# Rewriting a cross-attention and FFN block without loops, in groups of four token tiles, with 256-column first-layer matmuls

## The chip, the core and the metric

The kernel runs on one core of a Trainium2 chip. The core has a matrix engine (TensorE, "PE" in the profile), three engines for elementwise work (VectorE or "DVE", ScalarE or "ACT", GpSimd or "POOL"), a queue engine that issues transfers (SyncE, "SP"), and 16 DMA engines. The engines run their own instruction lists and meet at semaphores. TensorE writes only PSUM, whose banks hold 512 fp32 columns on 128 partitions; the other engines move results on to SBUF.

The metric is the device time of one execution in microseconds (us). Less is better.

## The reference, cut to what matters

```python
x: (2, 1024, 256)    ctx: (2, 77, 192)    HEADS = 8, DIM_HEAD = 64, FFN width 1024

xn = layernorm(x)                                   # no scale, no shift
q, k, v = xn @ Wq, ctx @ Wk, ctx @ Wv               # 8 heads of 64
attn = softmax(q k^T * 64 ** -0.5)                  # over the 77 context rows
x = x + (attn v) @ Wo + bo

h = layernorm(x)
g = layernorm(h) * gamma + beta                     # the FFN normalizes once more
w1 = (fc1_q - 128) * fc1_scales                     # scales by groups of 128 rows
w2 = (fc2_q - 128) * fc2_scales
x = x + h + 0.5 * (silu(g @ w1 + fc1_bias) @ w2 + fc2_bias)
```

Everything is fp32. A large product is made of three fast fp32r matmuls: each operand is split into an upper part `_hi` (a copy rounded to fp32r) and a lower part `_lo` (what the rounding left out), and hi·hi, hi·lo and lo·hi are summed in PSUM.

## The kernel before, in words

The 2048 tokens are 16 tiles of 128 rows. Two tiles are a unit (`UT = 2`, `W = 256` columns when transposed), so there are eight units, four to a batch.

**Prologue.** The context is transposed and projected to `kT` and `vT`. Wq and K are multiplied into one matrix per batch and head pair (`make_m`, L834: scores become `xn @ M`), V and Wo into another (`make_vw`, L848: the attention output becomes `probs @ VW`, with bo added by a one-row matmul, L862). Both are split into `_hi` on ScalarE and `_lo` on VectorE. The int32 FFN weights are shifted on ScalarE (L462, L483), multiplied by their scales on GpSimd (L309, L358) and split (L473, L488 on ScalarE, L351, L365 on GpSimd). Beta is carried through w1 into the first bias by 32 matmuls of two columns (L946). Batch 0's M, the first scores and all VW come first; batch 1's M last.

**One turn, `step(a)`,** in TensorE's order (L927 to L973): `scores(a,0)`, `scores(a,1)` (24 matmuls of 308 columns, into the two `work` tiles); `fc2(a-2,1)`, the second layer of one tile, 24 matmuls, with the four transposes of `hn` of unit a-1 in its middle; `fc1_pair(a-1,0)` and `(…,1)`; the ten transposes of unit a's probabilities; `fc1_pair` 2 and 3; `attention_out(a,0)`, `(a,1)` (30 matmuls); the four transposes of the next unit's `xn`; `fc2(a-1,0)`. So the second layer of one unit, the first of the next and the attention of the one after it are interleaved. Units 2 to 6 run in hardware loops (`Fori`, L976 and L978) on every engine; the rest is written out.

A pair (`fc1_pair`, L788) is two of the eight hidden blocks: 2 x 6 matmuls of 256 columns into one PSUM bank, `hid[p % 2]`. ScalarE empties it by two Silu activations of 256 columns (L446) and rounds `y` to `y_hi` in one of 512 (L450); GpSimd makes `y_lo` (L345). A bank is refilled when its Silu is done.

VectorE holds, in order: `shift_scores` (maximum L564, subtraction L566), `h_lo` (L585), `invert_sums` (L573, L576), `finish_tile` (L625), `normalize_x` (L526: `xn` of the next unit), `prob_lo` and `x_lo` (L557), `add_attention` with statistics (L597 to L601), `make_hn` and `make_ln` (L604). ScalarE holds the exponentials (L414), `h_hi` (L425, which multiplies by gamma), the copies of L419, and the Silu part; each turn it loads the Silu table early by a one-column activation (L495) and the Exp table before L414. GpSimd holds `normalize` (L317: probabilities times inverse sums), `residual` (L335, L337), `lower_y` (L345) and `rsqrt2` (L323 to L327).

SP issues the inputs at the start (x in three parts, one on ScalarE's queue) and stores each tile when it is finished.

## Time and profile before

| | |
|---|---|
| three executions | 208.28, 213.83, 213.53 us (median 213.53) |
| the profiled execution | 208.28 us, span of its instructions 206.5 us |
| busy share of the span | TensorE 95%, its weight loads 93%, VectorE 69%, GpSimd 56%, ScalarE 54% |
| matmul instructions | 1505 |
| granted TensorE clock, mean | 0.975 |

### The profile page before, as it was taken

To read this page: it belongs to the slowest core of one execution; us is meant where nothing else is said; L and a number is where in the kernel's file an instruction comes from. 1 tells how busy PE (TensorE), PEld (TensorE's weight loads), DVE (VectorE), ACT (ScalarE), POOL (GpSimd) and SP (SyncE) were. 2 spreads that over 40 slices of the span, in tenths; PEclk is the share of its full clock that TensorE was granted. 3 is DMA by queue.
4 is the path that set the end of the run, shared out by engine and by line. 5 is a ranking of instruction groups with operands and counts; after the bars stand their busy time and mean duration, and the time that the engine had idled before them with its cause. 6 is when DMAs were issued, how large, how long until landed. Compare 5 with 4: busy or idle time off the path is not lost.

```text
span 206.5 us, 4222 instructions
## 1 busy us (share of the span) xinstructions
PE 196.1 (95%) x1505; PEld 191.1 (93%) x1505; DVE 143.4 (69%) x286; ACT 110.6 (54%) x195; POOL 115.9 (56%) x111
## 2 busy tenths in 40 slices
PE   5999993999999999999999999999999999998994
PEld 5998873999999899999999999999999999997994
DVE  0487999788996794599459856984788478345341
ACT  2037481565573388348734863585368537840470
POOL 7032893598895767457734762486349543926400
PEclk9999998896799999999999999999999999999999
DMA  6999900000000000000000000000000000000101
GB/s 162 304 402 384 352 24 0 0 3 0 0 3 2 27 25 3 0 25 25 0 0 29 25 0 3 25 25 0 0 25 25 0 2 25 25 3 0 51 3 51
DMA packets 7707, 10.65 MB, mean 52 GB/s; under 512 B 488, under 2 KB 6415, under 8 KB 7567
## 3 DMA queue, kind: packets, MB, share of 16 engines
q1 hardware_dynamic: 7047, 9.69, 14.0%
q10 hardware_dynamic: 648, 0.79, 1.4%
q8 instruction: 8, 0.13, 0.3%
q14 instruction: 4, 0.03, 0.0%
HBM read 8.38 MB, written 2.10 MB: 51 GB/s over the span
## 4 chain that ended last, share of the span: by engine, by line
PE 81%; DVE 10%; POOL 3%; DMA 2%; issue 2%; ACT 1%; DVEq 0%; POOLq 0%
PE hid L799 23%; PE tok L814 14%; PE tok L785 14%; PE work L765 10%; PE work L773 4%; PE work L751 4%; PE tok L990 3%; DVE xn L526 3%; PE hid L946 2%; DMA ctx_sb<-in_ctx 2%; PE hid L840 2%; DVE vw_lo L547 2%; PE tok L831 2%; PE hid L831 1%; DVE probs L566 1%
## 5 line engine op out<-in xcount | busy, mean ns | idle before, releaser
L345 POOL TENSOR_TENSOR y_lo<-q_sb,y_hi 128x512 fp32r<-128x512 f32 x28 | 36.3, 1300 | 9.1 <-ACT y_hi L450 7.6
L799 PE MATMUL hid<-hT_hi,w_hi 128*128 128x256 f32 x128 | 38.2, 298 | 0.3 <-DVE hT_lo L585 0.3
L799 PE MATMUL hid<-hT_lo,w_hi 128*128 128x256 f32 x128 | 36.7, 287 | 0.0
L799 PE MATMUL hid<-hT_hi,w_lo 128*128 128x256 f32 x128 | 36.7, 287 | 0.0
L446 ACT ACTIVATE q_sb<-hid,b_eff 128x256 f32<-128x256 f32 x64 | 26.7, 470 | 10.5 <-PE hid L799 10.5
L317 POOL TENSOR_TENSOR probs<-probs,rsum 128x616 f32<-128x616 f32 x16 | 19.2, 1220 | 20.2 <-DVE rsum L576 20.2
L414 ACT ACTIVATE probs<-probs 128x616 f32<-128x616 f32 x16 | 11.5, 720 | 30.5 <-DVE probs L566 30.4
L814 PE MATMUL tok<-w_hi,y_hi 128*128 128x256 f32 x96 | 27.7, 289 | 0.0
L814 PE MATMUL tok<-w_lo,y_hi 128*128 128x256 f32 x96 | 26.7, 278 | 0.0
L814 PE MATMUL tok<-w_hi,y_lo 128*128 128x256 f32 x96 | 26.7, 278 | 0.0
L799 PEld LDWEIGHTS hid<-hT_hi,w_hi 128*128 128x128 f32 x128 | 25.2, 197 | 0.7 <-DVE hT_lo L585 0.5
L799 PEld LDWEIGHTS hid<-hT_lo,w_hi 128*128 128x128 f32 x128 | 25.1, 196 | 0.0
L799 PEld LDWEIGHTS hid<-hT_hi,w_lo 128*128 128x128 f32 x128 | 25.0, 196 | 0.0
L785 PE MATMUL tok<-vw_hi,pT_hi 128*128 128x256 f32 x80 | 23.1, 289 | 0.0
L785 PE MATMUL tok<-vw_hi,pT_lo 128*128 128x256 f32 x80 | 22.7, 284 | 0.0
L785 PE MATMUL tok<-vw_lo,pT_hi 128*128 128x256 f32 x80 | 22.7, 284 | 0.0
L526 DVE TENSOR_SCALAR xn<-x_sb,mv,rstd 128x256 f32 (+1 forms) x16 | 21.7, 1396 | 0.0
L450 ACT ACTIVATE y_hi<-q_sb 128x512 fp32r<-128x512 f32 x32 | 20.2, 633 | 1.0
L765 PE MATMUL work<-m_hi,xT_hi 128*128 128x308 f32 x64 | 19.6, 307 | 0.0
L765 PE MATMUL work<-m_lo,xT_hi 128*128 128x308 f32 x64 | 19.5, 305 | 0.0
L765 PE MATMUL work<-m_hi,xT_lo 128*128 128x308 f32 x64 | 19.5, 304 | 0.0
L814 PEld LDWEIGHTS tok<-w_lo,y_hi 128*128 128x128 f32 x96 | 18.1, 188 | 0.0
(131 smaller groups left out, 511.4 us busy)
## 6 DMA issues: line engine op xcount, KB each, us to landing
q_sb<-in_L_ffn_fc_q SPq DMA_DIRECT2D x2, 1024.0 KB, 12.7
out_x<-x_sb SPq DMA_DIRECT2D x16, 128.0 KB, 1.7
x_sb<-in_x SPq DMA_DIRECT2D x1, 1536.0 KB, 13.8
w_sb<-in_L_ffn_fc_scales SPq DMA_DIRECT2D x2, 512.0 KB, 12.1
w_sb<-in_L_ffn_fc_scales SPq DMA_DIRECT2D x1, 1024.0 KB, 16.5
wq_sb<-in_L_xattn_Wq SPq DMA_DIRECT2D x1, 512.0 KB, 6.4
wo_sb<-in_L_xattn_Wo SPq DMA_DIRECT2D x1, 512.0 KB, 9.2
wk_sb<-in_L_xattn_Wk ACTq DMA_DIRECT2D x1, 384.0 KB, 4.9
```

The lines of the kernel that those rows point to most:

```text
L317: nc.gpsimd.tensor_tensor(p, p, rsum[:, j, :].unsqueeze(2).to_broadcast([P, HEADS, J]), ALU.mult).then_inc(norm_done, 1)
L345: nc.gpsimd.tensor_tensor(y_lo[:, two, :], y[:, two, :], f32(y_hi[:, two, :]), ALU.subtract).then_inc(y_lo_done, 1)
L414: nc.scalar.activation(probs[:, j, 0:HJ], probs[:, j, 0:HJ], ACT.Exp).then_inc(exp_done, 1)
L446: last = nc.scalar.activation(y[:, m, :], hid[p % 2][:, q * W:(q + 1) * W], ACT.Silu, bias=b1_eff[:, m:m + 1])
L450: nc.scalar.activation(y_hi[:, 2 * p:2 * p + 2, :], y[:, 2 * p:2 * p + 2, :], ACT.Copy).then_inc(y_hi_done, 1)
L526: ins = nc.vector.tensor_scalar(xn[:, j, :], x_sb[:, bass.ds(t, 1), :], mv1[:, bass.ds(t, 1), 0], rstd1[:, bass.ds(t, 1)], ALU.subtract, A ...
L751: ins = nc.tensor.transpose(work[slot][:, c * W + j * P:c * W + (j + 1) * P], src[:, j, c * P:(c + 1) * P], ident[:, :])
L765: ins = mm(o, xt[:, c, j * P:(j + 1) * P], m[:, b, c, h, :], start=n == 0, stop=n == len(steps) - 1)
L773: ins = nc.tensor.transpose(work[PROB_SLOT[j]][:, m * P:(m + 1) * P], probs[:, j, m * P:(m + 1) * P], ident[:, :])
L785: ins = mm(tok[j][:, 0:D], p[:, j, m, :], v[:, b * JC + m, :], start=n == 0, stop=n == len(steps) - 1)
L799: ins = mm(hid[p % 2][:, q * W:(q + 1) * W], w[:, c, m * P:(m + 1) * P], h[:, c, :], start=n == 0, stop=n == len(steps) - 1)
L814: ins = mm(tok[j][:, 0:D], s[:, m, j * P:(j + 1) * P], w[:, m, :], start=n == 0, stop=n == 3 * M - 1)
```

## The change

The program is written anew, without loops, and its unit of FFN work is a quad of four tiles (two units; `QT = 4`, `NF = 4` quads):

- TensorE runs, for quad f with a = 2f + 2: four pieces of the first layer (the pairs of unit 2f), the probability transposes of unit a, four more pieces (the pairs of unit 2f + 1), then attention output of a, scores of a + 1, second layer of two and a half tiles, attention output of a + 1, scores of a + 2, the last tile's second layer, with the h transposes of a and a + 1 between. In the first and the last quad the h transposes of the second unit stand in the middle of the first layer.
- The quads can have 512-column first-layer matmuls; here `quads_in_halves` is all four, so each piece is a pair of hidden blocks of one unit by 256 columns.
- x is transposed as it is. The mean is taken out by centring Wq's rows, and the inverse deviation is the `scale` of the exponential. `normalize_x` is gone.
- ScalarE applies gamma and beta in place in PSUM (`h_hi`: two activations), then makes `hT_hi` in a third; the beta matmuls are gone. The inner residual is one activation per tile (`residual`) from two small factors that GpSimd makes in `rsqrt2`; `make_ln` and GpSimd's L335 are gone.
- The weights are dequantized on VectorE, in halves (`dequantize`), from separate scale buffers, and split in halves.
- bo is split and brought into a spare row of VW by DMA; gamma, beta and b1 arrive by DMA one value to a partition; x comes in four groups, with statistics for a group at a time.
- Batch 1's M stands ahead of unit 1's scores, its VW behind unit 0's attention output.
- PSUM is four banks in the order that the table `order` lists (H0, H1 for transposes of x and h and the first layer; T0, T1 for token rows) and two score tiles. Every wait names its bank's count.
- The last quad's `y_lo` is made on GpSimd as in the others (before: VectorE, L736).

The core of the diff: the new lines and those kept, in its order (GpSimd, ScalarE, VectorE, TensorE); what was taken out is printed with the kernel before.

```diff
+        quads_in_halves = range(NF)
+        def halves(f):
+            return f in quads_in_halves
...
+                def h_hi(a):
+                    r = wait_filled(act, f"HT{a}")
                     for c in range(C):
+                        ins = nc.scalar.activation(r[:, c * W:(c + 1) * W], r[:, c * W:(c + 1) * W], ACT.Identity,
+                                                   bias=beta_sb[:, c:c + 1], scale=gamma_sb[:, c:c + 1])
+                    ins.then_inc(h_done, 1)
+                    act.wait_ge(h_done, a + 1)
+                    cols = slice((a % 2) * W, (a % 2 + 1) * W)
+                    nc.scalar.activation(hT_hi[:, :, cols], r[:, :].rearrange("p (c n) -> p c n", c=C), ACT.Copy).then_inc(h_hi_done, 1)
...
+                normalize(0, 1)
+                lower_w1(0)
+                rsqrt2(0)
+                lower_w1(1)
+                normalize(1, 0)
+                normalize(1, 1)
...
+                for f in range(NF):
+                    a = UT * f + 2
+                    if a < NA:
+                        normalize(a, 0)
+                        normalize(a, 1)
+                    lower_y(f, 0)
+                    lower_y(f, 1)
+                    add_b2(a - 1)
+                    for n in range(2, M):
+                        lower_y(f, n)
+                    if f == 0:
+                        rsqrt1(3)
+                    if a < NA:
+                        rsqrt2(a)
+                        normalize(a + 1, 0)
+                        normalize(a + 1, 1)
+                        add_b2(a)
+                        rsqrt2(a + 1)
...
+                for f in range(NF):
+                    a = UT * f + 2
                     nc.scalar.activation(table_probe[:, :], neg_half[:, 0:1], ACT.Silu)
+                    for n in range(4):
+                        hidden(f, n)
+                    if f in (0, NF - 1):
+                        h_hi(a - 1)
+                    if f == NF - 1:
+                        residual(a - 1)
+                    if a < NA:
+                        prob_hi(a, 0)
+                        prob_hi(a, 1)
+                    if f == 0:
+                        residual(1)
+                    for n in range(4, M):
+                        hidden(f, n)
+                    if a < NA:
+                        nc.scalar.activation(table_probe[:, :], neg_half[:, 0:1], ACT.Exp)
                         x_hi(a + 1)
+                        exponential(a + 1, 0)
+                        exponential(a + 1, 1)
+                        h_hi(a)
+                        residual(a)
+                        prob_hi(a + 1, 0)
+                        prob_hi(a + 1, 1)
+                        if a + 2 < NA:
+                            x_hi(a + 2)
+                            exponential(a + 2, 0)
+                            h_hi(a + 1)
+                            exponential(a + 2, 1)
+                            residual(a + 1)
...
+                dve.wait_ge(q1_in, 16)
+                dve.wait_ge(s1_in, 16 * C)
+                for c in range(C):
+                    dequantize(q1_sb, s1_sb, slice(c, c + 1), w1_done)
...
+                shift_scores(1, 0)
+                shift_scores(1, 1)
                 add_attention(0, 0)
+                invert_sums(1, 0)
                 add_attention(0, 1)
+                invert_sums(1, 1)
+                for n in range(3):
+                    vw_lo_part(1, n)
                 make_hn(0)
+                h_lo(0)
+                prob_lo(1, 0)
+                prob_lo(1, 1)
+                stats1(2)
+                x_lo(2)
...
+                        add_attention(a + 1, 0)
+                        add_attention(a + 1, 1)
+                        if a + 2 < NA:
+                            shift_scores(a + 2, 0)
+                            make_hn(a + 1)
+                            finish_tile(f, 3)
+                            h_lo(a + 1)
+                            shift_scores(a + 2, 1)
+                            invert_sums(a + 2, 0)
+                            invert_sums(a + 2, 1)
...
+                    if halves(f):
+                        h, p = n // (M // 2), n % (M // 2)
+                        if p == 0:
+                            wait_freed(pe, f"HT{UT * f + h}")
+                        r = emptied(name)
                         for q in range(2):
+                            m = 2 * p + q
+                            for i, (wt, ht, c) in enumerate(steps):
+                                ins = mm(r[:, q * W:(q + 1) * W], wt[:, c, m * P:(m + 1) * P], ht[:, c, h * W:(h + 1) * W],
+                                         start=i == 0, stop=i == len(steps) - 1)
...
+                scores(1, 0)
+                scores(1, 1)
+                attention_out(0, 0)
+                attention_out(0, 1)
+                for n in range(3):
+                    make_vw(1, n)
+                h_transposes(0)
+                prob_transposes(1, 0)
+                prob_transposes(1, 1)
+                x_transposes(2)
+                scores(2, 0)
+                attention_out(1, 0)
+                attention_out(1, 1)
+                scores(2, 1)
+                pe.wait_ge(w1_split, C)
+                for f in range(NF):
+                    a = UT * f + 2
+                    for n in range(4):
+                        fc1(f, n)
+                    if f in (0, NF - 1):
+                        h_transposes(a - 1)
+                    if a < NA:
+                        prob_transposes(a, 0)
+                        prob_transposes(a, 1)
+                    for n in range(4, M):
+                        fc1(f, n)
+                    if f == 0:
+                        pe.wait_ge(w2_split, 2)
+                    if a == NA:
+                        for t in range(QT):
+                            fc2(f, t)
+                        continue
+                    x_transposes(a + 1)
+                    attention_out(a, 0)
+                    attention_out(a, 1)
+                    scores(a + 1, 0)
+                    scores(a + 1, 1)
+                    fc2(f, 0)
+                    h_transposes(a)
+                    fc2(f, 1)
+                    fc2(f, 2, range(4))
+                    prob_transposes(a + 1, 0)
+                    prob_transposes(a + 1, 1)
+                    fc2(f, 2, range(4, M))
+                    if a + 2 < NA:
+                        x_transposes(a + 2)
+                    attention_out(a + 1, 0)
+                    attention_out(a + 1, 1)
+                    if a + 2 < NA:
+                        scores(a + 2, 0)
+                        fc2(f, 3)
+                        h_transposes(a + 1)
+                        scores(a + 2, 1)
                     else:
+                        fc2(f, 3)
```

## Rows read from the trace of the kernel before

**Rows 1.** The page's first part: busy time of each engine.
```profile
PE 196.1 (95%) x1505; PEld 191.1 (93%) x1505; DVE 143.4 (69%) x286; ACT 110.6 (54%) x195; POOL 115.9 (56%) x111
```

**Rows 2.** Windows: stretch, then busy time (instructions) by engine, granted clock, DMA.
```profile
34.55:37.66 3.11, 3.11 (x14) 3.08 (x14) 2.47 (x5) 1.25 (x3) 0.00 (x0) 0.50 0.00 0
...
47.90:54.60 6.70, 6.70 (x33) 6.70 (x33) 6.57 (x12) 3.56 (x6) 4.87 (x3) 0.50 0.00 0
...
91.04:111.25 20.21, 20.21 (x170) 20.08 (x169) 14.70 (x28) 12.30 (x23) 11.64 (x12) 1.00 0.04 13
...
192.49:206.50 14.01, 11.37 (x96) 11.18 (x96) 3.90 (x7) 5.62 (x12) 0.76 (x1) 1.00 0.12 39
```

**Rows 3.** Chain of waits: start, microseconds, engine, tile, line; prologue, then one turn.
```profile
6.58 1.02 PE hid L831 x4
...
13.55 0.53 PE tok L840 x4
...
16.01 0.65 PE work L751 x4
...
93.56 2.83 PE hid L799 x24
...
103.98 0.44 PE work L751 x4
...
104.41 2.74 PE tok L814 x24
...
107.15 3.40 PE work L765 x24
```

**Rows 4.** Timeline of TensorE: start, duration, line, operation, tiles; idle time before in brackets.
```profile
21.80 1.89 PE L859 MATMUL hid<-wo_sb,vT 128*128 128x256 f32 x8
...
23.52 0.59 PE L859 MATMUL tok<-wo_sb,vT 128*128 128x256 f32 x2
...
34.55 1.40 PE L840 MATMUL hid<-kT,wqT 128*128 128x154 f32 x4 [3.77 <-DVE vw_lo L547]
...
189.81 0.66 PE L751 MATMUL work<-ident,hn 128*128 128x128 f32 x4 [1.02 <-DVE hn L604]
```

**Rows 5.** Timeline of VectorE, prologue and loop.
```profile
26.81 5.89 DVE L526 TENSOR_SCALAR xn<-x_sb,mv,rstd 128x256 f32<-128x256 f32 x2
...
57.09 0.39 DVE L519 BATCH_NORM_STATS2 bn<-x_sb 128x6 f32<-128x256 f32 x1
...
57.62 0.39 DVE L519 BATCH_NORM_STATS2 bn<-x_sb 128x6 f32<-128x256 f32 x1
...
108.89 0.80 DVE L564 TENSOR_REDUCE smax<-work 128x8 f32<-128x616 f32 x1
...
109.72 0.80 DVE L566 TENSOR_TENSOR probs<-work,smax 128x616 f32<-128x616 f32 x1
```

**Rows 6.** Timeline of ScalarE, one turn of the loop.
```profile
104.45 0.60 ACT L419 ACTIVATE xT_hi<-work 128x512 fp32r<-128x512 f32 x1 [2.44 <-PE work L751]
...
111.73 0.84 ACT L425 ACTIVATE hT_hi<-work,vec_cols 128x256 fp32r<-128x256 f32 x2 [0.46 <-PE work L751]
...
112.46 0.72 ACT L414 ACTIVATE probs<-probs 128x616 f32<-128x616 f32 x1
...
113.19 1.28 ACT L495 ACT_TABLE_LOAD   x1
...
114.49 0.20 ACT L495 ACTIVATE table_probe<-neg_half 128x1 f32<-128x1 f32 x1
...
115.35 0.84 ACT L446 ACTIVATE q_sb<-hid,b_eff 128x256 f32<-128x256 f32 x2 [0.66 <-PE hid L799]
...
116.76 0.82 ACT L446 ACTIVATE q_sb<-hid,b_eff 128x256 f32<-128x256 f32 x2
```

**Rows 7.** Timeline of GpSimd, prologue.
```profile
25.58 2.39 POOL L317 TENSOR_TENSOR probs<-probs,rsum 128x616 f32<-128x616 f32 x2 [0.71 <-DVE rsum L576]
...
28.03 4.53 POOL L351 TENSOR_TENSOR w_lo<-w_sb,w_hi 128x2048 fp32r<-128x2048 f32 x1
```

More of the change, by code:

```diff
@@ L508, in _ @@
-                step(1, first=True)
-                with act.Fori(2, LAST) as a:
-                    step(a)
-                step(LAST, last=True)
-                h_hi(LAST, slot=1, last=True)
-                for p in range(HP):
-                    hidden(LAST, p)
+                for c in range(C):
+                    act.wait_ge(w1_done, c + 1)
+                    nc.scalar.activation(w1_hi[:, c, :], w1_sb[:, c, :], ACT.Copy).then_inc(w1_hi_done, 1)
+                exponential(1, 0)
@@ new lines, in _ @@
+                exponential(1, 1)
+                for n in range(3):
+                    vw_hi_part(1, n)
+                act.wait_ge(vec_in, 16 * 3)
+                h_hi(0)
+                residual(0)
+                prob_hi(1, 0)
+                prob_hi(1, 1)
+                x_hi(2)
+                for n in range(2):
+                    half = slice(n * M // 2, (n + 1) * M // 2)
+                    act.wait_ge(w2_done, n + 1)
+                    nc.scalar.activation(w2_hi[:, half, :], w2_sb[:, half, :], ACT.Copy).then_inc(w2_hi_done, 1)
@@ L743, in _, with emptied, fill @@
                 mm = nc.tensor.matmul
-                def transposes(slot, src, use):
-                    if not (isinstance(use, int) and use < 2):
-                        pe.wait_ge(work_freed, use - 1)
+                def emptied(name):
+                    bank, n = place[name]
+                    if n:
+                        pe.wait_ge(freed[bank], n)
+                    return ps[bank]
+                def fill(name, ins):
+                    ins.then_inc(filled[place[name][0]], 1)
@@ new lines, in warm, with project @@
+                def warm(n):
+                    for _ in range(n):
+                        mm(scores_ps[1][:, 0:P], ident[:, :], ident[:, :], start=True, stop=True)
+                def project(what, n, weight):
+                    r = emptied(f"{what}{n}")
+                    for q in range(2):
+                        k = 2 * n + q
+                        for i in range(2):
+                            ins = mm(r[:, q * BJ:(q + 1) * BJ], weight[:, i, k * P:(k + 1) * P], ctxT[:, i, :], start=i == 0, stop=i == 1)
+                    fill(f"{what}{n}", ins)
```

1109 lines of the change are left out of this document (497 added, 612 removed), and 4 rows, old and new, of the table order.

## The prediction

> **What bounds the kernel now.** The page's table of engines comes first: TensorE is busy 196.1 of 206.5 us, and the next engine, VectorE, 143.4 [rows 1]. The windows say where. One turn of the loop (a unit of two tiles) is the stretch 91.04 to 111.25: 20.21 us in which TensorE has no gap, at full clock, while VectorE works 14.7, ScalarE 12.3 and GpSimd 11.6 [rows 2]. The chain of waits prices the sections of that turn: 24 first-layer matmuls in 2.83 (so a pair of hidden blocks, 12 matmuls, in 1.42), 24 second-layer matmuls 2.74, the scores of two tiles 3.40, four transposes 0.44 [rows 3]. Nothing short of fewer or faster matmuls shortens the loop; there is no stall in it to take away.
>
> What can be won lies before 55 us. TensorE idles 3.77 us behind VectorE's lower parts of the value weights [rows 4], then runs 3.11 us at a granted clock of 0.50, and another 6.70 us at 0.50 behind the two-column beta matmuls [rows 2, 4]. The cause of the idle time is on VectorE: two normalizations of 256 columns last 5.89 us while GpSimd is in its long operations [rows 5, 7].
>
> **The change, work first.** All first-layer matmuls stay at 256 columns, six per half bank, so each unit issues the same matmuls as before; eight units at 20.21 are 161.7 us. Unrolling removes loop branches that the trace shows at no cost, since TensorE has no gap there. Before the units stand: two warm-up matmuls instead of five, so the key projection starts at about 6.3 (estimate, was 6.58); key projection, query transposes and value projection, 6.58 to 13.55, 6.97; the score matrices of both batches, 13.55 to 16.01 for one, 4.9 together [rows 3]; the value matrices, 32 instructions by 0.215 (eight from 21.80 to 23.52), 6.9 [rows 4]. Gone are the 32 beta matmuls, the four bias matmuls and the vector transpose. Work ends at 6.3 + 7.0 + 4.9 + 6.9 + 161.7 = 186.8; behind TensorE's end lie 2.6 us of finish and store (14.01 minus 11.37) [rows 2]. Floor: 189.4, if nothing waits.
>
> VectorE loses xn and ln and gains four dequantizations of 1024 columns, ScalarE gains the residual and a second pass over h, GpSimd loses the weight products. None of these totals reaches TensorE's, so they count only where TensorE waits for one of them. That depends on order, so I lay the new program out with durations of before.
>
> **Waits ahead of the first FFN section.** Prices: maximum and subtraction of a score tile 0.80 each, statistics of one x tile 0.53 (57.09 to 57.62), a probability product 1.20, GpSimd's lower part of 2048 columns 4.53, so 2.3 for a half; exponential 0.72 [rows 5, 6, 7].
> - Projections to first scores: Wq is centred with a column sum, which VectorE makes behind the key copies and statistics. XT0 and M0 start 0.9 late, scores(0,0) 1.0 late behind the last m_lo.
> - The second batch's M and the first probability transposes follow vw_lo and x_lo on VectorE: 1.9, then 0.95 until prob_lo frees the score bank.
> - VW1.2 needs its bank back from a VectorE that has done the dequantizations, two shifts and the attention additions first: 1.05. TensorE is here at about 43.3.
> - h_transposes(0): GpSimd's order is rsqrt2(0), lower_w1(1), then normalize(1,·). hn comes behind rsqrt2, runs into lower_w1 as the 5.89 us row did, and is ready about 47.3; the two products end about 48.7. So 4.0 and 0.6.
> - scores(2,0): x_lo(2) stands on VectorE behind prob_lo(1,1) and the statistics of four tiles (2.1 us). TensorE is done with XT2 at about 49.9 and the scores can start at 55.15: 5.25.
> Sum 15.65; FC1(0) starts near 62. Before, it began within the stretch 47.90 to 54.60 [rows 2], with the scores and the attention output of one unit less done, and with the beta matmuls, which the new kernel lacks, done: the prologue is no gain. After so long an idle time the row of before has 3.11 us at half clock [rows 2], 1.6 lost; I count it once.
>
> **Waits in the quads.** The weakest place is where quad f ends. TensorE's order is scores(a+2,0), fc2(f,3), h_transposes(a+1), scores(a+2,1), fc1(f+1,0). Counted from the end of attention_out(a+1): 1.7, 4.45, 4.9, 6.6; two hidden pairs fit in the two H banks, until 9.45. The third needs the first Silu. Ahead of it stand, in order: h_hi (0.84 and a copy of 0.6) and h_lo, 7.0; shift of the second score tile, 8.6; its exponential, 9.3; the residual's two activations, 10.15; the Silu table, 1.28 + 0.20, 11.6; Silu, 0.84, 12.5 [rows 5, 6]. TensorE waits 3.05. Before, the whole of fc2(a-2,1) lay between scores and first layer and covered this; now 2.84 us of matmuls do. It happens for quads 1 and 2: 6.1; at quad 0, with no h on the way, 1.8.
> - HT1 and HT7 stand in the middle of their quad. ScalarE is 1.41 us behind TensorE at pair 3 (a pair each 1.41, 115.35 to 116.76) [rows 6], then h_hi 1.45, h_lo 0.6: 3.5 us, of which the transposes cover 0.44 (and PT(2) 1.1 in quad 0). Waits 3.05 at HT7, some 2.5 at HT1 with ScalarE's backlog.
> - Small ones, three times each: the Exp table and x_hi in front of scores(a+1), 0.3; normalize(a+1,·), which waits for inverse sums that stand behind h_lo, 0.9. Together 3.6.
> Sum 17.05.
>
> All counted: 189.4 + 15.65 + 17.05 = 222.1 us. The waits below 2 us (6.4 in the prologue, 5.4 here) are differences of long hand sums and may be half of that: 216.2. The middle is 219.2; with the 1.6 for the clock, 220.8. The profiled execution took 208.28 for a span of 206.5, 1.8 around it: 222.6, **about 223 us**. It is the quickest of the three times shown, whose median is 213.53.
>
> ScalarE's table switch is priced by the row: 1.28, and the next activation starts at its end [rows 6]. The Trainium skill, "ScalarE: Activation LUTs", section "What ACT_TABLE_LOAD costs", adds a drain of some 1.38 us to each; the trace does not show it. By the page, three starts of quads would each wait that much longer, an estimate of 4 us more.
>
> **Rivals.**
> - *The clock falls at each long wait.* An idle time of 3.77 us was followed by 3.11 us at 0.50; the gap of 1.02 near the end by none (the last stretch is at 1.00) [rows 2, 4]. My gaps of 3.05 lie between, nearer the long one. If three of them and HT0's lose 1.6 each: 223 + 6.4 = 229. The Trainium skill says in "TensorE: Matmul & The Clock Gate", section "Why this matters for your kernels", that idle gaps between bursts put the clock back to half; the trace agrees for 3.77. 0.15.
> - *The waits overlap.* A wait moves what follows it, and the producers catch up meanwhile; if the prologue loses 10 and the quads 11: 189.4 + 21 + 1.8 = 212. For it: VectorE no longer makes xn (two tiles 5.89 us in its worst row) and ln. Against it: the three long chains begin at TensorE's own results. 0.17.
> - *TensorE stays fed: the other side.* If the Silu chain at the quad's start is hidden (residual and table load off its path: it needs 9.45 instead of 12.5) and the prologue's h and statistics come early, 11 us of short waits are left: 189.4 + 11 + 1.8 = 202. It decides once the 3 us waits at the quads are under 0.5 and FC1(0) starts before 52. Against it: ScalarE runs in order, and the load can't pass the exponential. 0.15.
> - My forecast, 217 to 227: 0.53.
>
> **Numbers.** 207 to 231: 207 leaves out the fed case (0.15) and little else. About 2% is what a measurement of this kernel can tell from no change. Slower takes the forecast, the clock case and a small part of the overlap case: 0.71; same 0.13; faster 0.16.
>
> **What would show it.** TensorE's idle list: VectorE's xT_lo in front of scores at 50 to 55; in front of hidden pairs, Silu at the start of quads 1 and 2 (3 us each) and hT_lo in mid-quad 0 and 3; hn in front of h transposes. TensorE busy some 190 at a span of 221. First-layer matmuls at the old pitch, 0.118. I am wrong if FC1(0) starts near 50 or if quads last 40.4 us each instead of 45.

## The result, and the profile after

| | median | runs | ratio of times, 95% interval |
|---|---|---|---|
| kernel before, same chip | 210.0 us (206.5 to 214.0) | 12 | |
| kernel after | 238.3 us (235.0 to 240.8) | 12 | 1.141, 1.135 to 1.147 |

The change costs 14%. The direction is the forecast one, the size is not: 238 lies beyond the range's upper end of 231. (Some executions run at a lower clock and take up to 3% longer; the medians of this table contain them, the ratios and all times of kernels further down leave them out: 237.4 us for the kernel after.)

The profiled execution took 236.27 us for a span of 234.5. From its page, the busy time that answers to [rows 1], and the granted clock in 40 slices of the span:

```profile
PE 197.4 (84%) x1470; PEld 190.7 (81%) x1470; DVE 117.2 (50%) x238; ACT 116.6 (50%) x215; POOL 105.9 (45%) x128
...
PEclk9999999975897799999988999999979999999999
```

No engine but TensorE is near the span. TensorE has 35 matmuls fewer than before and is still as busy (197.4 against 196.1): something made the rest slower. The digits show where, each dip below 9 being a place of lower clock.

The longest waits, from the timeline of TensorE (columns as in [rows 4]); the one at 168.80 (3.62, ScalarE's `y`) repeats that at 121.02:

```profile
46.00 0.68 PE L741 MATMUL H<-ident,hn 128*128 128x128 f32 x4 [3.96 <-DVE hn L582]
...
54.41 0.60 PE L785 MATMUL scores<-m_hi,xT_hi 128*128 128x308 f32 x1 [4.74 <-DVE xT_lo L545]
...
69.02 0.39 PE L819 MATMUL H<-hT_hi,w_hi 128*128 128x256 f32 x1 [2.12 <-ACT y L421]
...
77.24 0.58 PE L819 MATMUL H<-hT_hi,w_hi 128*128 128x256 f32 x1 [2.04 <-DVE hT_lo L589]
...
121.02 0.39 PE L819 MATMUL H<-hT_hi,w_hi 128*128 128x256 f32 x1 [3.63 <-ACT y L421]
...
215.29 0.38 PE L819 MATMUL H<-hT_hi,w_hi 128*128 128x256 f32 x1 [3.39 <-DVE hT_lo L589]
```

Before, the whole list was 3.77, 1.02 and little else [rows 4], 7.8 us in all; now all gaps sum to 34.5. Behind each of the seven but the last stands a stretch at about half clock. Windows (columns as in [rows 2]); the last two are the stretch from the middle of quad 0 up to the next long wait, and the end of the kernel behind the 3.39, both at 1.00:

```profile
46.00:49.90 3.90, 3.67 (x18) 3.27 (x18) 0.69 (x1) 3.08 (x7) 1.40 (x2) 0.56 0.00 0
53.10:60.20 7.10, 5.79 (x25) 5.82 (x26) 3.40 (x6) 2.12 (x2) 3.64 (x3) 0.52 0.00 1
70.00:73.80 3.80, 3.80 (x21) 3.80 (x21) 0.00 (x0) 2.70 (x6) 3.80 (x4) 0.55 0.02 6
77.24:80.80 3.56, 3.56 (x17) 3.56 (x18) 3.32 (x14) 1.98 (x5) 2.10 (x2) 0.52 0.00 0
121.50:125.00 3.50, 3.50 (x20) 3.50 (x18) 0.00 (x0) 2.92 (x7) 3.18 (x3) 0.51 0.00 0
169.00:172.70 3.70, 3.70 (x20) 3.70 (x20) 0.00 (x0) 3.13 (x7) 3.10 (x3) 0.55 0.00 0
81.00:121.00 40.00, 35.10 (x286) 34.28 (x284) 22.85 (x46) 19.47 (x36) 18.75 (x25) 1.00 0.04 14
216.00:232.00 16.00, 15.90 (x141) 15.71 (x139) 1.33 (x4) 5.56 (x12) 8.37 (x7) 1.00 0.08 26
```

Summed over half-microsecond slices, (1 minus granted clock) times length is 12.1 us, against 5.1 before. Some 0.7 of the 12.1 lies in idle time, since the clock was low already at 53.1, ahead of the scores of 54.41, and costs nothing there. What it does to a section stands in the chain of waits, where 24 first-layer matmuls took 2.83 before [rows 3]:

```profile
121.02 4.64 PE H L819 x24
168.80 4.64 PE H L819 x24
```

The long chain at a quad's start, on ScalarE (columns as in [rows 6]). VectorE's shift of the second score tile ends late because `h_lo` stands ahead of it, the exponential waits for that (2.30), then the residual and the table load follow, and only then the first Silu:

```profile
113.01 0.99 ACT L397 ACTIVATE H<-H,vec 128x256 f32<-128x256 f32 x2 [0.79 <-PE H L741]
114.03 0.60 ACT L402 ACTIVATE hT_hi<-H 128x512 fp32r<-128x512 f32 x1
116.93 0.81 ACT L388 ACTIVATE probs<-probs,rstd 128x616 f32<-128x616 f32 x1 [2.30 <-DVE probs L553]
117.64 1.08 ACT L409 ACTIVATE x_sb<-x_sb,res_shift,res_scale 128x256 f32<-128x256 f32 x2
118.74 1.28 ACT L470 ACT_TABLE_LOAD   x1
120.03 0.20 ACT L470 ACTIVATE table_probe<-neg_half 128x1 f32<-128x1 f32 x1
120.14 0.82 ACT L421 ACTIVATE y<-H,vec 128x256 f32<-128x256 f32 x2
```

The two prologue chains, on VectorE (first block; its last row is `hn` in a quad) and GpSimd (second block): `hn` lasts 3.11 us beside `lower_w1(1)` of 2.34, where the same two operations last 0.73 in a quad (111.29), and `xT_lo` stands behind `pT_lo` and four tiles of statistics (51.48 to 53.61).

```profile
42.84 3.11 DVE L582 TENSOR_SCALAR hn<-x_sb,mv,rstd 128x256 f32<-128x256 f32 x2
...
50.01 1.56 DVE L566 TENSOR_TENSOR pT_lo<-scores,pT_hi 128x640 fp32r<-128x640 f32 x2 [0.88 <-ACT pT_hi L392]
51.48 0.42 DVE L506 BATCH_NORM_STATS2 bn<-x_sb 128x6 f32<-128x256 f32 x1
...
53.61 0.66 DVE L545 TENSOR_TENSOR xT_lo<-H,xT_hi 128x512 fp32r<-128x512 f32 x1
...
111.29 0.73 DVE L582 TENSOR_SCALAR hn<-x_sb,mv,rstd 128x256 f32<-128x256 f32 x2
```

```profile
42.24 2.34 POOL L308 TENSOR_TENSOR w_lo<-q_sb,w_hi 128x1024 fp32r<-128x1024 f32 x1
```

### The profile page after: what moved, and what is told of

Read it like the earlier page. It is cut to its first block, busy times and chain, and to the rows that moved or that the text cites. A ratio compares the mean times of both kernels' runs of the same rounds, so it can differ in the third digit from the quotient of the medians.

```text
span 234.5 us, 3720 instructions
## 1 busy us (share of the span) xinstructions
PE 197.4 (84%) x1470; PEld 190.7 (81%) x1470; DVE 117.2 (50%) x238; ACT 116.6 (50%) x215; POOL 105.9 (45%) x128
## 4 chain that ended last, share of the span: by engine, by line
PE 53%; ACT 22%; DVE 15%; issue 5%; POOL 3%; POOLq 0%; ACTq 0%; DVEq 0%
PE T L842 14%; PE H L819 13%; PE scores L785 11%; PE T L805 7%; ACT y L421 6%; ACT H L397 3%; POOL probs L269 3%; DVE hT_lo L589 2%; PE H L741 2%; ACT hT_hi L402 2%; DVE probs L553 2%; PE scores L719 2%; ACT pT_hi L392 2%; ACT L485 2%; ACT L470 2%
## 5 line engine op out<-in xcount | busy, mean ns | idle before, releaser
L819 PE MATMUL H<-hT_hi,w_hi 128*128 128x256 f32 x128 | 39.0, 304 | 14.8 <-ACT y L421 9.4
L300 POOL TENSOR_TENSOR y_lo<-y,y_hi 128x512 fp32r<-128x512 f32 x32 | 40.8, 1287 | 9.3 <-ACT y_hi L425 8.3
L819 PEld LDWEIGHTS H<-hT_hi,w_hi 128*128 128x128 f32 x128 | 26.9, 210 | 15.9 <-ACT y L421 10.0
L819 PE MATMUL H<-hT_lo,w_hi 128*128 128x256 f32 x128 | 38.4, 300 | 0.0
L819 PE MATMUL H<-hT_hi,w_lo 128*128 128x256 f32 x128 | 38.3, 299 | 0.0
L842 PE MATMUL T<-w_hi,y_hi 128*128 128x256 f32 x128 | 36.1, 282 | 0.0
L842 PE MATMUL T<-w_hi,y_lo 128*128 128x256 f32 x128 | 35.6, 278 | 0.0
L842 PE MATMUL T<-w_lo,y_hi 128*128 128x256 f32 x128 | 35.6, 278 | 0.0
L819 PEld LDWEIGHTS H<-hT_hi,w_lo 128*128 128x128 f32 x128 | 27.0, 211 | 0.0
L819 PEld LDWEIGHTS H<-hT_lo,w_hi 128*128 128x128 f32 x128 | 26.8, 210 | 0.0
## 6 DMA issues: line engine op xcount, KB each, us to landing
x_sb<-in_x SPq DMA_DIRECT2D x1, 1024.0 KB, 10.9
x_sb<-in_x SPq DMA_DIRECT2D x1, 512.0 KB, 12.9
```

The source lines that it names most:

```text
L300: nc.gpsimd.tensor_tensor(y_lo[:, two, cols], y[:, slot, :].rearrange("p (q c) -> p q c", q=2), f32(y_hi[:, two, cols]), ALU.subtract).the ...
L819: ins = mm(r[:, q * W:(q + 1) * W], wt[:, c, m * P:(m + 1) * P], ht[:, c, h * W:(h + 1) * W], start=i == 0, stop=i == len(steps) - 1)
L842: ins = mm(o, yt[:, m, t * P:(t + 1) * P], wt[:, m, :], start=m == 0 and i == 0, stop=m == M - 1 and i == 2)
```

## The experiments

Theory: the time is waits of TensorE that the new order makes, plus the clock that is lost behind most of them. Rivals: the low clock only fills time in which TensorE would wait anyway; the 256-column form costs the time; a wait taken away in one place comes back in the next. Twelve kernels, all timed against the kernel before on the same chip. "Idle" is the sum of TensorE's gaps of 0.15 us and more, "lost" the clock sum as above, both of the profiled execution. The transposes of the first x start at 12.3 to 13.2 us in the traces of these kernels, whatever was edited behind them, so spans compare to somewhat under 1 us.

| kernel | median us | ratio, 95% interval | span | TensorE busy | idle | lost |
|---|---|---|---|---|---|---|
| after | 237.4 | 1.141, 1.135 to 1.147 | 234.5 | 197.4 | 34.5 | 12.1 |
| 1 seven waits filled | 228.4 | 1.100, 1.091 to 1.110 | 226.4 | 206.7 | 17.1 | 0 |
| 2 order at quads' ends | 231.6 | 1.113, 1.106 to 1.120 | 230.2 | 195.2 | 32.3 | 8.5 |
| 3 quads 1, 2 at 512 columns | 235.4 | 1.132, 1.121 to 1.142 | 235.1 | 199.2 | 33.3 | 15.4 |
| 4 order in the prologue | 233.9 | 1.124, 1.107 to 1.142 | 233.8 | 198.6 | 31.7 | 13.7 |
| 5 orders 2 and 4, and h(7) | 225.0 | | 223.6 | 194.6 | 26.4 | 8.5 |
| 6 only the quads' waits filled | 231.5 | | 230.0 | 205.1 | 22.3 | 6.8 |
| 7 orders as 5, six waits filled | 222.7 | 1.070, 1.068 to 1.072 | 220.8 | 200.8 | 17.4 | 1.7 |
| 8 as 7, quads 1, 2 at 512 | 224.9 | 1.082, 1.077 to 1.086 | 224.6 | 203.0 | 18.9 | 3.4 |
| 9 as 7, one filling moved | 220.6 | 1.059, 1.055 to 1.063 | 218.8 | 200.4 | 15.8 | 0 |

Where no ratio stands, there are only two executions of the kernel before to compare with (206.7 and 208.3 us), too few for an interval. The 233.9 of kernel 4 rests on two executions as well (235.6 and 232.3).

**1. The clock held.** TensorE multiplies the identity by itself in its seven longest waits, into a bank that is empty; nothing else is changed. (One of the seven calls, ahead of scores(2,0), stands behind the wait for the score bank.)

```diff
+                def keep(n, bank):
+                    for _ in range(n):
+                        mm(bank[:, 0:P], ident[:, :], ident[:, :], start=True, stop=True)
...
+                keep(15, emptied("HT0"))
                 h_transposes(0)
...
                     for n in range(4):
+                        if n == 2 and f < NF - 1:
+                            keep(8 if f == 0 else 14, emptied(f"AO{a}.0"))
                         fc1(f, n)
```

> The changed kernel with extra identity matmuls of 128 columns in TensorE's seven longest waits (15 ahead of the h transposes of unit 0, 16 ahead of the scores of unit 2, 8, 14 and 14 ahead of the third pair of quads 0, 1 and 2, 7 and 13 ahead of the fifth pair of quads 0 and 3). They write PSUM that is overwritten afterwards, add no wait and are sized at 0.22 us each to fit inside the waits, so the order and length of all waits stay. Clock theory (half-clock stretches after the waits cost about 12 of the 234.5 us): the half-clock stretches go, except perhaps one in the prologue; 225 to 229 us by the clock, 9 to 12 less than the changed kernel. Rival (the low clock costs little, the time is lost in the waits and in more work): within 2 us of the changed kernel, or slower by what the extra matmuls overrun, up to 3 us.

Measured: 228.4. Quad 1's start in TensorE's timeline, and the groups of the extra matmuls (174 instructions in all, two for each `mm`; busy us and mean ns of one behind the bar):

```profile
111.89 3.29 PE L723 MATMUL T<-ident 128*128 128x128 f32 x28
115.67 0.39 PE L823 MATMUL H<-hT_hi,w_hi 128*128 128x256 f32 x1 [0.49 <-ACT y L421]
```

```profile
L723 PE MATMUL T<-ident 128*128 128x128 f32 x112 | 13.3, 275 | 0.0
...
L723 PE MATMUL scores<-ident 128*128 128x128 f32 x32 | 3.8, 278 | 2.6 <-DVE pT_lo L566 2.6
L723 PE MATMUL H<-ident 128*128 128x128 f32 x30 | 3.6, 279 | 0.5 <-DVE vw_lo L539 0.5
```

The third hidden pair still waits for the first Silu as long as before (3.29 filled and 0.49 empty, against 3.63), and the clock is full everywhere. More matmuls, 9.0 us less time, as expected (9 to 12): the lost clock is shown as a cause. The groups sum to 20.7 us, so the program's own matmuls take 206.7 - 20.7 = 186.0 at full clock. With that, the profiled execution of after adds up: 186.0 of work, 197.4 - 186.0 = 11.4 lost to the clock, 34.5 of waits, 2.6 behind TensorE's end: 234.5 to the rounding. Holding the clock doesn't give all of the 11.4 back: the waits, filled and empty, grow from 34.5 to 37.8 (20.7 + 17.1), and the span is 8.1 shorter.

**6. Only the quads' waits filled.**

> The unrolled kernel with the extra identity matmuls in the waits of the quads alone (at the start of the third hidden pair, and in the middle of quads 0 and 3); the two long waits of the prologue, 3.96 and 4.74, stay empty. Clock theory: the half-clock stretches behind the prologue's two waits (46.5 to 49.9 and 53.1 to 60.2, 5.2 us lost) stay, the four in the quads (7.0 us lost) go: 231 to 233 us, between the 238.3 of the kernel after the change and the 228.4 with all seven waits filled. If one early low-clock stretch sets the whole run's level, filling the quads changes nothing or all: 238 or 228.

Measured: 231.5, and the page's row of digits keeps the prologue's dips alone:

```profile
PEclk9999999857699999999999999999999999999999
```

That is as expected (231 to 233). The clock is lost place by place, where the waits are; no early event sets the level of the run.

**2. The order at the quads' ends.**

```diff
                         scores(a + 2, 0)
+                        scores(a + 2, 1)
                         fc2(f, 3)
                         h_transposes(a + 1)
-                        scores(a + 2, 1)
...
                             exponential(a + 2, 0)
+                            exponential(a + 2, 1)
+                            nc.scalar.activation(table_probe[:, :], neg_half[:, 0:1], ACT.Silu)
                             h_hi(a + 1)
-                            exponential(a + 2, 1)
-                            residual(a + 1)
```

VectorE follows (both shifts ahead of `hn`), the residual goes behind the first four hidden pairs, and GpSimd makes four `y_lo` ahead of `add_b2` instead of two.

> Only the order at the ends of quads 0 and 1 is changed: TensorE does scores(a+2,1) ahead of fc2(f,3), VectorE and ScalarE follow, the Silu table is loaded behind the second exponential and ahead of h_hi, and the residual of unit a+1 comes behind the first four hidden pairs. Chain theory (h_hi, h_lo, second shift, exponential, residual and table stand ahead of the first Silu and make the waits of 3.63 and 3.62): both waits fall under 0.5, and the two half-clock stretches behind them go too; together 6.5 from waits and 3.4 from the clock, so 8 to 11 us less than the changed kernel. Rival (ScalarE's throughput in the first layer is the limit, and it hands the time back later in the quad): the waits move to the fourth to eighth pair, and under 4 us are gained.

Measured: 5.8 less by the medians, between the two expectations. The span is 4.3 shorter, half of it waits (idle 34.5 to 32.3) and half the clock (TensorE busy 197.4 to 195.2 with the same matmuls). The chain is gone from ScalarE, but what replaces the wait is the next producer: the second pair now waits for `hT_lo`, which frees its bank, and the seventh for `y` 0.7, in part what the rival said.

```profile
116.27 0.39 PE L822 MATMUL H<-hT_hi,w_hi 128*128 128x256 f32 x1 [1.64 <-DVE hT_lo L592]
```

The 1.64 is not followed by half clock. But the wait of 3.49 in the last quad now is (210 to 214 at 0.57), where after's 3.39 was not, so that the clock gives 2.2 us instead of the 3.4 expected. The order is one cause; the expectation of 8 to 11 took the wait of 3.63 as gone where 2.3 of it, nearly two thirds, moved to other producers.

**3. Two quads at 512 columns**, `quads_in_halves = (0, NF - 1)`.

> Quads 1 and 2 with 512-column matmuls in the first layer, nothing else: 48 matmuls by about 0.22 in place of 96 by 0.118, one Silu of 512 columns in place of two of 256. If the 256-column form is what costs the time, the kernel comes near the one before (210 to 220). By my theory it is the order of the rewrite: TensorE's work shrinks by about 0.7 us per quad, the wait for the first Silu stays about 3.5, ScalarE's pace of 1.41 a pair becomes 1.2; 1 to 4 us less than the changed kernel.

Measured: 2.0 less by the medians, with intervals of the ratios that overlap, so not told apart from after. The start of quad 1 has 0.79 for `hT_lo` and then

```profile
119.41 0.50 PE L827 MATMUL H<-hT_hi,w_hi 128*128 128x512 f32 x1 [2.37 <-ACT y L428]
```

followed by the same half clock (120.0 to 123.5). The wait is 0.5 shorter, and the profiled span no shorter (235.1, in the slowest of its four executions). The time is far from the 210 to 220 of the rival: the form is not what costs the 28 us.

**4. The order of the prologue.** GpSimd makes both lower parts of w1 ahead of `rsqrt2(0)`; VectorE takes the statistics of the third group right behind `make_hn(0)`, in its wait for `hT_hi`.

```diff
                 lower_w1(0)
-                rsqrt2(0)
                 lower_w1(1)
+                rsqrt2(0)
...
                 make_hn(0)
+                stats1(2)
                 h_lo(0)
                 prob_lo(1, 0)
                 prob_lo(1, 1)
-                stats1(2)
                 x_lo(2)
```

> Two orders in the prologue only: GpSimd makes the second half of w1_lo ahead of rsqrt2(0) instead of behind it, and VectorE takes the statistics of tiles 4 to 7 right behind hn of unit 0, while ScalarE and TensorE work on h, instead of behind the probabilities. Theory (hn waits behind GpSimd's 2.34 us operation, and 2.1 us of statistics stand ahead of xT_lo): the wait of 3.96 ahead of the h transposes falls to about 1.7, that of 4.74 ahead of scores(2,0) to about 2.5 to 3, and some 3 us of half clock go: 4 to 9 us less than the changed kernel. Rival (another chain through ScalarE and GpSimd's products ends as late): under 2 us.

Measured: 3.5 less by the medians, where 4 to 9 were expected; the intervals of the ratios overlap, so it isn't told apart from after. The two waits did shrink, by 2.5:

```profile
45.08 0.66 PE L741 MATMUL H<-ident,hn 128*128 128x128 f32 x4 [2.84 <-DVE hn L582]
...
51.36 0.60 PE L785 MATMUL scores<-m_hi,xT_hi 128*128 128x308 f32 x1 [3.36 <-DVE xT_lo L545]
```

Part of that went to the clock: the low stretch is now one piece from 46 to 57, another stands at 210 to 217.5, behind the wait for `hT_lo` of the last quad, and 13.7 is lost instead of 12.1. Besides, 3.5 us lie behind TensorE's end in this trace instead of 2.6, which the edit doesn't explain. So 2.8 us less idle time made the profiled span 0.7 shorter. A shorter wait is worth its length only if the clock behind it doesn't change.

**5. The three orders together.** New is the last quad, where `fc2(2, 3)` moves behind the transposes of h(7) and `finish_tile(2, 3)` behind `h_lo(7)`.

> The unrolled kernel with three hand orders at once, all at 256 columns: the order at the quads' ends with the Silu table and both score tiles ahead (as run alone before), the order of the prologue with the lower part of the first-layer weights ahead of the reciprocal root and the statistics behind the first h (as run alone), and new: in the last quad the second layer of the last tile of quad 2 put behind the transposes of h(7), so that 0.7 us of matmuls lie in the wait for hT_lo. If waits add up: the span of 234.5 loses 4.3 (quads), 2.9 (prologue) and about 1.2 (h(7)), and comes to 226 with the same 12 us lost at half clock; median 226 to 230. The rival, that a wait taken away in one place comes back in the next and the clock decides: 231 to 235, no better than the better of the two alone.

Measured: 225.0, below the 226 to 230 of "add up". The wait of 3.39 is 0.67, so this edit gave 2.7 where 1.2 was expected. Waits add up: 34.5 to 26.4, against 7.7 by the three edits one by one (2.2, 2.8 and 2.7). The expectation kept the 12 us of lost clock; here 8.5 were lost, and of the 10.9 by which the span is shorter 8.1 are waits and 2.8 TensorE's faster clock.

**7. The orders and the filling.** The waits of 1.6 us and more that are left are filled.

> The unrolled kernel with the three hand orders together (as run before: 225.0 us, 26.4 us idle, 8.5 lost at half clock) and extra identity matmuls in the six waits of 1.6 us and more that are left. If the two causes are separate and add up, the half-clock stretches go and the order stays: 225.0 minus 8.5 gives 216 to 218 us, with TensorE at full clock from 6 us on and the same waits. Rival, that the extra matmuls or the faster clock push the other engines back and new waits open: 220 or more. Either way it stays above the kernel before, since the waits (about 25 us, filled or not) are against 7.8 there.

Measured: 222.7; the expectation of 216 to 218 missed, and the time is in the rival's range. One filling stood behind the wait for the score bank; timeline of TensorE and window of it:

```profile
49.95 4.08 PE L726 MATMUL scores<-ident 128*128 128x128 f32 x20 [2.67 <-DVE pT_lo L569]
53.78 0.39 PE L792 MATMUL scores<-m_hi,xT_hi 128*128 128x308 f32 x1
```

```profile
49.95:53.78 3.83, 3.83 (x20) 3.83 (x21) 3.54 (x4) 1.48 (x3) 1.52 (x3) 0.56 0.00 0
```

The clock had fallen in the 2.67 of idle time ahead of it, the extra matmuls ran at half of it for 3.8 us, and the scores started at 53.78, where without them (kernel 5) they had started at 52.15.

**9. That filling moved** into the empty bank of attention output, right behind the transposes of x(2):

```diff
-                pe.wait_ge(freed["S0"], 4)
-                keep(10, scores_ps[0])
+                keep(12, emptied("AO1.0"))
                 scores(2, 0)
```

> The unrolled kernel with the three orders and the extra matmuls, with one change: the extra matmuls of the wait in front of scores(2,0) no longer stand behind the wait for the score bank (pT_lo), where they began only at 49.95 after 2.67 us of idle time and then ran at half clock till 53.78, past the moment at which xT_lo was at hand. They now go to the empty bank of attention output, 12 of them, right behind the transposes of x(2). If that misplacing is what came back, the half-clock stretch at 49.5 to 53.5 goes and scores(2,0) starts 1.5 to 2.5 us earlier: 222.7 falls to 219 to 221. Rival, that the clock lost in the prologue is hidden by the waits anyway (TensorE waits there for VectorE, whatever its own clock): 222 to 223.

Measured: 220.6, inside the 219 to 221 expected, and full clock throughout; scores(2,0) starts 2.2 earlier.

```profile
47.35 2.84 PE L726 MATMUL T<-ident 128*128 128x128 f32 x24
51.60 0.38 PE L792 MATMUL scores<-m_hi,xT_hi 128*128 128x308 f32 x1 [1.41 <-DVE xT_lo L548]
```

The rest of kernel 7's miss is hidden clock: kernel 5 lost 8.5 us and kernel 9 none, but the span fell only 4.8 (223.6 to 218.8). The first-layer start tells why: 61.96 in kernel 5, 58.66 in kernel 9, 3.3 (0.3 of it an earlier start of the whole prologue) of the 6.8 us that the low stretch of 44.5 to 58.5 had lost. There TensorE waits for VectorE right after, and a slow TensorE eats into its own wait. So the rival has a part: in the prologue about half of the lost clock is hidden. In the quads little is: kernel 6 loses 5.3 less to the clock than after and has a span 4.5 shorter.

**8. The form alone.** Kernel 7 with quads 1 and 2 at 512 columns.

> The same kernel as the one with the three orders and the extra matmuls, but with quads 1 and 2 on 512-column first-layer matmuls. With the clock held and the waits filled, what is left between the two is the form itself: in the traces the first layer's matmuls have a pitch of 0.118 at 256 columns and 0.235 at 512, so no gain from the matmuls; the 512 form waits at a quad's start for both halves of h before its first matmul, which costs 0.5 to 1 us in each of two quads, and its first Silu comes 1.4 us later. Expected: within 2 us of the 256-column version. A theory by which 256 columns cost TensorE time would have it 4 us or more faster.

Measured: 2.2 us slower than kernel 7, just beyond the 2 expected; nothing speaks for the 4 us faster of the other theory. The profiled execution (226.3) is the slowest of the four, with a stretch of half clock at 28.0 to 31.5 that kernel 7 doesn't have; the other three (224.3 to 225.3) have the mean clock of kernel 7, 0.992, and are still 1.6 and more slower. In the trace the start of each of quads 1 and 2 has a wait of 1.76 for `hT_lo` instead of 0.30, of which 0.7 comes back in its later waits, some 1.5 us in both. So the form's own cost lies in its waits, and 256 columns cost no time.

**The kernel before, improved.** Its one long wait (3.77) stands behind a VectorE whose two normalizations of unit 1 last 5.89 us [rows 4, 5]. In the first kernel they move behind the last `vw_lo`; in the second behind `prob_lo`, with TensorE's transposes of them between the two attention outputs; in the third the two-column beta matmuls are split as well, three steps between the two score tiles, two ahead of the h transposes and three behind. (The excerpt is of the second.)

```diff
-                    if n == 1:
-
-                        dve.wait_ge(work_filled, x_use(0) + 1)
...
-                        normalize_x(1)
                 prob_lo(0, 0)
                 prob_lo(0, 1)
+                dve.wait_ge(work_filled, x_use(0) + 1)
...
+                normalize_x(1)
```

> The kernel before, with one edit: VectorE normalizes unit 1 (two 256-column passes that last 5.89 us beside GpSimd's long subtraction) behind the last of the vw_lo subtractions instead of behind the second. TensorE's wait of 3.77 at 34.55 is for a bank that vw_lo frees; vw_lo is then done at about 29 instead of 34.5, and the wait moves to xn, ready at about 33.2 when GpSimd's operation ends. Expected: attention output at 34 instead of 36.45, a wait of 1 to 2 us that is not followed by half clock: 2.4 and 1.6, together 2 to 4 us less than before, ratio 0.98 to 0.99. Rival: prob_lo and m_lo stand behind xn and come as late as before: no change.

> The kernel before with VectorE's normalization of unit 1 behind prob_lo, and TensorE's transposes of it between the attention outputs of the first two tiles. With the normalization behind vw_lo alone the wait had become 2.59 for pT_lo at 33.20. Now pT_lo should be ready at about 31.2, so attention output starts there, 2.0 earlier; xn is at hand well before the transposes. The half-clock stretch behind the beta matmuls (46 to 50) stays. Expected span 201.5 to 202.5, time 203.5 to 204.5, ratio to before 0.975 to 0.985. Rival: the scores of unit 1 then wait for xT_lo, which comes later than before, and take 1 to 2 us of it back: ratio 0.985 to 0.995.

> The kernel before with the late normalization of unit 1, and the eight steps of two-column beta matmuls split: three between the scores of the two tiles of unit 1, two ahead of the transposes of h, three behind, instead of three ahead of the transposes and five behind, all after the scores. The wait of 1.47 for hn at 42.69 is then filled by two beta steps, and the first layer starts at 45.2 instead of 46.86; the half-clock stretch of 43.5 to 50.5 gets shorter or goes. Expected: 2 to 4 us less than the 205.7 of that kernel, 202 to 204, ratio 0.97 to 0.98. Rival: the first layer waits for hT_lo instead and the clock falls as before: no gain, 205 to 206.

| kernel | median us | ratio, 95% interval | span | idle | lost |
|---|---|---|---|---|---|
| before | 206.5 to 208.3 | | 206.5 | 7.8 | 5.1 |
| 10 normalization behind `vw_lo` | 205.6 | | 203.8 | 7.8 | 1.9 |
| 11 behind `prob_lo` | 205.7 | 0.988, 0.986 to 0.989 | 203.5 | 5.9 | 3.4 |
| 12 and beta split | 204.9 | 0.984, 0.974 to 0.993 | 203.4 | 6.4 | 3.4 |

TensorE's timeline of kernels 10, 11 and 12, in this order:

```profile
33.20 0.63 PE L751 MATMUL work<-ident,xn 128*128 128x128 f32 x4 [2.59 <-DVE pT_lo L557]
```

```profile
31.27 0.36 PE L783 MATMUL tok<-vw_hi,pT_hi 128*128 128x256 f32 x1
...
42.69 0.66 PE L749 MATMUL work<-ident,hn 128*128 128x128 f32 x4 [1.47 <-DVE hn L604]
...
46.86 0.56 PE L797 MATMUL hid<-hT_hi,w_hi 128*128 128x256 f32 x1
```

```profile
45.20 0.36 PE L797 MATMUL hid<-hT_hi,w_hi 128*128 128x256 f32 x1 [0.70 <-DVE hT_lo L585]
...
47.98 0.58 PE L797 MATMUL hid<-hT_hi,w_hi 128*128 128x256 f32 x1 [0.97 <-DVE b_eff L694]
```

Kernel 10 has two executions at 205.6, against 206.7 and 208.3 of the kernel before. It keeps 7.8 us of idle time, but its 2.59 is not followed by half clock: its 2.7 us of span come from the clock alone (lost 5.1 to 1.9). Kernel 11 brings attention output to 31.27 as expected (31.2), and no score waits for `xT_lo`; it misses the expected 203.5 to 204.5, and its ratio is in the rival's range for another reason, the wait for `hn` and a half-clock stretch from 43.5 to 50.5 instead of 46 to 50. Kernel 12 starts the first layer at 45.20 to the digit, then waits 0.97 for the bias, and the half clock comes at 46.5 to 53.5, over real matmuls instead of beta's; of 1.7 us, 0.8 are left by the medians, and the expected 202 to 204 is missed. The ratios of kernels 11 and 12 lie below 1 with their whole intervals, by 1.2% and 1.6%, which is less than the 2% that this study counts as a difference; between the two nothing is settled.

## Why the prediction was wrong in size

**The work: right.** 186.8 with 1.5 of idle time at the start, so 185.3 of matmuls; 186.0 measured at full clock. The form of the first layer (256 or 512 columns) is without effect, as kernels 3 and 8 show.

**The waits, all counted: right.** 15.65 in the prologue, 14.0 measured; 17.05 in the quads, 19.0 measured; 32.7 and 33.0. That the sums agree to 0.3 is partly luck, since the prologue was 1.6 too high and the quads 1.9 too low. Most single terms held too:

| wait | forecast | measured |
|---|---|---|
| HT0 for `hn` | 4.0 | 3.96 |
| scores(2,0) for `xT_lo` | 5.25 | 4.74 |
| Silu, quads 1 and 2 | 3.05 each | 3.63, 3.62 |
| Silu, quad 0 | 1.8 | 2.12 |
| HT1, HT7 for `hT_lo` | 2.5, 3.05 | 2.04, 3.39 |
| `normalize(a+1,·)`, a quad | 0.9 | 0.84 to 0.85 |
| XT0/M0, scores(0,0) | 0.9, 1.0 | 0.94 and 0.21, 1.12 |
| second batch's M | 1.9 | 0.43 and 1.33 |
| score bank for unit 1 | 0.95 | 1.11 |
| VW1.2 | 1.05 | 0.20 |
| PT(1) for the products | 0.6 | none |
| scores(a+1) for `xT_lo`, a quad | 0.3 | 0.45, 0.58, 0.59 |

The Silu chain was short by 0.6, of which 0.5 are items priced from the old rows: h_hi and its copy take 0.99 and 0.60, the residual 1.08 and the exponential with a scale from SBUF 0.81, where 0.84, 0.60, 0.85 and 0.72 had been taken.

**Failed step 1, the waits below 2 us taken at half.** The prediction subtracted 2.9 us since they "are differences of long hand sums and may be half of that". They came to 11.6 us of the 11.8 written down (5.3 of 6.4 in the prologue, 6.3 of 5.4 in the quads). Some of these terms came out smaller (1.9 as 1.76, 1.05 as 0.20) and some larger (1.8 as 2.12, 0.3 as 0.58), and the sum should have stood at 222.1. That long hand sums err is a reason for a wider range, not for a smaller sum.

**Failed step 2, the clock: "I count it once", 1.6 us.** Measured 11.4. Waits of 3.96, 4.74, 2.12, 2.04, 3.63 and 3.62 were each followed by 3.5 to 7 us at about 0.5, and the last one, 3.39, by none. The trace of before had one long wait, and it was followed by half clock; the prediction used this for one of its own, and put the case of more at 0.15 and at 1.6 for each of four. Applied to each of its six waits of 2.5 us and more, the row's 1.6 would have given 9.6, and to all eight of 1.8 us and more 12.8. The Trainium skill says in "TensorE: Matmul & The Clock Gate", section "Why this matters for your kernels", that idle gaps between bursts put the clock back to half. The trace agrees for six of its seven longest gaps. This is the rival that came nearest (229).

Together: work 0.7, the waits as counted 0.3, their halving 2.9, the clock 9.8; sum 13.7, which is the span of 234.5 less the forecast 220.8. The median in the result's table lies another 2.0 above the profiled execution.

**Right otherwise.** The table load is 1.28 and the next activation starts at its end (118.74, 120.03); no drain is added. The rivals "waits overlap" (21 us of waits) and "TensorE stays fed" (11) are refuted: 33.0 us of waits behind the first 1.5. As for what would show it, TensorE's idle list names the places and releasers that were forecast; but the first section was to start near 62 and the quads to last 45 each, and they started at 64.0, 114.5, 162.3 and 205.6: 50.5, 47.8 and 43.4, the last of these in a quad that has no scores of a further unit to issue. Much of the difference is the clock, which lost 5.1 us ahead of 64.0 and 3.4 in the first quad.

**Why the rewrite loses at all.** Its matmuls are some 5 us shorter at full clock (186.0 against 196.1 - 5.1 = 191.0; 3.5 by kernel 9, whose own matmuls take 200.4 - 12.9 = 187.5). The waits are what it loses by. The old order puts a whole second layer of one tile between the scores of both tiles and the first layer; the new one has its second score tile right ahead of the first layer. Kernel 2 tests this: with `fc2(f,3)` put back between them the waits in quad 1's first layer fall from 3.63 to 2.34 and don't go. With the best orders tried and full clock (kernel 9) TensorE still waits, filled or empty, 12.9 + 15.8 = 28.7 us against 7.8. That the rest, too, is a matter of order is argued from the places of the waits and not shown. How much of this a better order could still take is open; the waits of about 1 us in the prologue were not attacked.

## What to carry to other kernels

Price an idle gap of a busy TensorE at its length plus what the clock takes behind it; here six gaps of 2 to 5 us were 20 us of waits, and half clock took 11 more, of which 8 came back when the clock was held. Sum hand-laid waits as they come out, without a discount for doubt, and keep the doubt for the range. When an order is mended, look at the next producer in the line: taking a wait of 3.6 off ScalarE's chain left 1.6 behind VectorE's; and put dummy matmuls at the start of a gap: behind a part of the wait they can come too late for the clock, as in kernel 7.

## What the runs showed of the hardware that was not expected

- Gaps of 2.04 and 2.12 us were followed by 3.5 us at 0.50 to 0.55, a gap of 3.39 (after, at 215.29) and one of 2.59 (kernel 10) by full clock; gaps of 1.64 and 1.65 (kernels 2 and 5) by full clock. Length alone doesn't decide.
- The same gap goes either way. The 1.33 at 28.03 in kernel 8 was followed by 3.5 us at 0.51, while the same gap was followed by full clock in after and in the eight other kernels that have it. The wait for the score bank ahead of scores(2,0) was 2.58 in kernel 1, with full clock behind it, and 2.67 in kernel 7, with 0.56.

```profile
28.00:31.50 3.50, 3.47 (x15) 3.45 (x16) 2.30 (x5) 0.85 (x2) 1.25 (x2) 0.51 0.01 1
```

- Each stretch of half clock in these traces, that of before included, lost 1.7 us of clock or two, three or four times that (3.4, 5.1, 6.8), whatever the length of the gap.
- In kernel 4 the gap in front of the last quad's second half (3.39 in both) came with 7.5 us of low clock, in after with none. What decides is open.
- Two normalizations of 256 columns on VectorE last 5.89 (before), 3.11 (after) or 2.72 us (kernel 10) beside a GpSimd operation over 1024 or 2048 columns, and 0.73 in a quad of after, where GpSimd has none of these; in kernel 10 they end 0.5 us after GpSimd's. In kernel 4, where `hn` runs beside GpSimd's products of 616 columns instead, they last 1.99.
